# An embedding tower on one core: the gathers' index load moves to GpSimd's queue, and TensorE warms up on zeros

### What is the reference?

```python
e = stack([tbl_f[ids[:, f]] for f in range(26)], axis=1)      # 512 x 26 x 128
T = concat([r_dense[:, None, :], e], axis=1)                  # 512 x 27 x 128
Z = einsum('bnd,bmd->bnm', T, T)[:, iu0, iu1]                 # 351 pairs, i < j
h = concat([Z, r_dense], axis=1)
h = maximum(h @ W_top1 + b_top1, 0.0)                         # 512 x 512
h = maximum(h @ W_top2 + b_top2, 0.0)                         # 512 x 256
y = h @ W_top3                                                # 512 x 1
```

### What was edited?

GpSimd issues the load of `idx` on its own queue, as its first instruction; SyncE no longer does. VectorE first writes a tile `warm` of zeros, and the warm-up matmuls read it; TensorE waits for `ident` after them.

```diff
+        warm = sb("warm", [P, P])
...
+        warm_zero = sem("warm_zero")
...
         @block.sync
         def _(sp):
-            sp.dma_start(idx[:, :, :], ids).then_inc(ids_in, 16)
             sp.dma_start(raw[:, 0, 0:HEAD, :], small[0][:, 0:HEAD, :]).then_inc(head_in, 16)
...
         @block.gpsimd
         def _(pool):
+            pool.dma_start(idx[:, :, :], ids).then_inc(ids_in, 16)
             pool.memset(ident[:, :], 1.0).then_inc(id_zero, 1)
...
+            pe.wait_ge(warm_zero, 1)
+            for n in range(WARM):
+                pe.matmul(pT[0][:, 0, :], warm[:, :], warm[:, :], start=True, stop=True)
             pe.wait_ge(id_done, 1)
-
-            for n in range(WARM):
-                pe.matmul(pT[0][:, 0, :], ident[:, :], ident[:, :], start=True, stop=True)
...
+            dve.memset(warm[:, :], 0.0).then_inc(warm_zero, 1)
             dve.memset(zT[:, :, :, :], 1.0)
```

### Where does the old version spend its time?

How to read it: one execution, slowest core, us unless ns; L and a number is a source line. 1 busy time by engine, 2 the same in 40 slices (tenths; PEclk the granted TensorE clock), 3 DMA queues, 4 the chain that set the end, 5 groups by cost and what they waited for, 6 DMA issues and landing times.

```text
span 106.6 us, 2528 instructions
## 1 busy us (share of the span) xinstructions
PE 100.8 (95%) x1015; PEld 71.1 (67%) x1019; DVE 73.5 (69%) x191; ACT 45.4 (43%) x109; POOL 62.6 (59%) x72
## 2 busy tenths in 40 slices
PE   4989999999999999999999999999899979998991
PEld 4834445454545444546996668999799959996790
DVE  5199999999999999999924950059705970069601
ACT  4280677260513321321708916099209951196020
POOL 2177777777777777777777777777777730000000
PEclk9999999999999999999999999999999999999999
DMA  1999968374745658992221122121121110000000
GB/s 27 227 325 402 366 238 263 87 188 158 232 128 129 228 144 235 368 331 75 62 55 51 49 52 55 49 75 52 51 55 49 52 49 6 0 6 0 0 0 1
DMA packets 6796, 13.12 MB, mean 123 GB/s; under 512 B 1904, under 2 KB 4080, under 8 KB 6784
## 3 DMA queue, kind: packets, MB, share of 16 engines
q1 hardware_dynamic: 4560, 8.56, 24.1%
q0 software_dynamic: 2080, 4.26, 14.9%
q10 hardware_dynamic: 144, 0.13, 1.0%
HBM read 12.95 MB, written 0.00 MB: 121 GB/s over the span
## 4 chain that ended last, share of the span: by engine, by line
POOL 56%; issue 19%; PE 11%; DMA 6%; ACT 4%; POOLq 1%; DVE 0%; DVEq 0%
POOL rows L237 56%; PE pZ L308 4%; DMA idx<-ids 4%; ACT zT L488 3%; PE pT L337 3%; DMA rows<-tbl,idx 2%; PE pG L354 2%; POOLq L81 1%; PE pH L354 1%; PE pG L345 1%; PE pH L327 0%; PE pG L327 0%; DVE h L468 0%; ACT h L516 0%; PE pT L251 0%
## 5 line engine op out<-in xcount | busy, mean ns | idle before, releaser
L237 POOL DMA_INDIRECT rows<-tbl,idx x65 | 61.8, 951 | 23.0 <-issue 19.5
L442 DVE TENSOR_SCALAR hot<-ids_all,row_s 128x512 bf16<-128x512 int16 x78 | 25.3, 393 | 2.3 <-DMA ids_all<-ids_small 2.3
L488 ACT ACTIVATE vec<-pZ 128x512 f32<-128x512 f32 (+1 forms) x8 | 10.4, 1304 | 28.4 <-PE pZ L285 28.4
L488 ACT ACTIVATE zT<-pZ 30x96 f32<-30x96 f32 x64 | 15.4, 241 | 16.3 <-PE pZ L308 15.5
L451 DVE COPY_PREDICATED zT<-take_s,pZ 32x96 f32<-32x96 int32 x16 | 4.2, 263 | 22.2 <-ACT zT L488 21.8
L308 PE MATMUL pZ<-vec 128*64 128x54 f32 x512 | 15.8, 223 | 0.3 <-DVE zT L456 0.3
L308 PEld LDWEIGHTS pZ<-vec 128*64 128x64 f32 x512 | 15.3, 138 | 1.1 <-ACT vec L488 0.7
L275 PE MATMUL pZ<-hot,raw 128*128 128x512 bf16 x61 | 15.0, 379 | 0.7 <-DVE hot L442 0.3
L280 PE MATMUL pZ<-hot,rest 128*128 128x512 bf16 x63 | 15.1, 379 | 0.1
L285 PE MATMUL pZ<-hot,low 128*128 128x512 bf16 x64 | 15.1, 379 | 0.0
L453 DVE COPY_PREDICATED zT<-take_s,pZ 30x96 f32<-30x96 int32 x48 | 12.5, 260 | 0.9
(11 more groups left out here) (53 smaller groups left out, 77.6 us busy)
## 6 DMA issues: line engine op xcount, KB each, us to landing
raw<-small SPq DMA_DIRECT2D x9, 512.0 KB, 4.1
ids_all<-ids_small SPq DMA_DIRECT2D x9, 128.0 KB, 4.6
rows<-tbl,idx POOLq DMA_INDIRECT x65, 3.2
w1z_s<-w1z SPq DMA_DIRECT2D x1, 768.0 KB, 6.6
w_s<-w SPq DMA_DIRECT2D x1, 512.0 KB, 7.3
raw<-small SPq DMA_DIRECT2D x1, 384.0 KB, 4.4
dnT<-dense SPq DMA_DIRECT2D x1, 256.0 KB, 6.0
w1d_s<-w1d SPq DMA_DIRECT2D x1, 256.0 KB, 5.4
```

Of the source, the lines that this page charges most:

```text
L237: pool.indirect_dma_start(rows[:, t, f, :], None, tables[f], bass.IndirectOffsetOnAxis(ap=idx[:, t, f:f + 1], axis=0)).then_inc(got[t][c], 16)
L442: dve.tensor_scalar(hot[:, n % RING, :], ids_all[:, o, :], row_s[:, k:k + 1], None, ALU.is_equal).then_inc(hot_done, 1)
L488: return act.activation(to, of, ACT.Copy)
```

### How fast was the old version?

| what | value |
|---|---|
| time, median of 3 runs | 108.06 us (107.83 to 108.4) |
| the profiled execution | 108.36 us, its span 106.6 us |
| TensorE busy | 100.8 us (95%) |
| VectorE busy | 73.5 us (69%) |
| GpSimd busy | 62.6 us (59%), of it 61.8 us in the 65 gathers |
| TensorE's granted clock | full speed in all 40 slices of the span |

### What did the forecast say?

The prediction took the indices' landing, through GpSimd's gathers, to bound the kernel, with at most 0.68 us to win. Only the earlier landing counted, the rest cancelling: 108.06 - 0.45 = 107.6 us, range 107.1 to 108.3 us.

### Faster or slower?

Slower: a run takes 4.3% more time than it did.

| what | before | after |
|---|---|---|
| time, median (range) | 107.94 us (107.66 to 108.4), 4 runs | 112.52 us (112.26 to 113.23), 4 runs |
| ratio, 95% interval | 1 | 1.043 (1.040 to 1.046) |
| the profiled execution, its span | 108.36 us, 106.6 us | 112.37 us, 110.6 us |
| mean granted TensorE clock | 1.0 | 0.985 |

The account below looks back on a forecast made before the run.

Parts of the forecast that it names:

- the landing of the indices sets the end: Whole kernel: GpSimd's back-to-back gathers start at the indices' landing; the last, at 87.86 us, releases TensorE's last transposes.
- The bound on what could be won: TensorE's last transposes: it stands still there for 0.68 us, so at most that can come off.
- the warm-up and the later `ident` and `row_s` cost nothing: Start: ident and row_s come about 1 us later; VectorE still waits until 4.96 us, the warm-up still runs 3.78 us.
- the price of the index load on GpSimd's queue: Start: issued at 0.80 us, the load lands at about 4.2 us instead of 4.67, 0.45 us gained.
- matters little: Start, SP queue: first raw loads leave 0.43 us earlier, with little effect because the one-hot tiles set the pace.
- The other side: Start: raw loads crowd ids_all or index load; VectorE or gathers start 0.6 us later, 108.7 us; slower by over 0.5%: 0.11.

### Why was the prediction wrong?

**The main cause.** On GpSimd's queue the index load is no longer the first work of the DMA engines; the raw loads are, and the indices land at 6.36 us instead of 4.67. With that load alone put back as SyncE's first, and the new warm-up kept, the kernel took 107.76 us, a ratio of 0.998 (0.996 to 1.001) to before. So all of the 4.3% hangs on the load's place. In the two profiled spans it came to 4.0 us (4.58 us between the medians, as the kernel before was profiled in an execution 0.42 us above its median), in three parts:

- The indices land late: the first gather starts at 6.63 instead of 4.94 us, 1.69 us. Of this 0.53 us is the start of the load (1.34 against 0.81 us; why GpSimd starts its DMA that much later is open) and 1.16 us its longer way. With SyncE's loads held back until the indices had landed, the same GpSimd load took 2.57 us instead of 5.02, so the other loads beside it make it long. Whether GpSimd's queue comes off worse among them is not settled: third on SyncE's own queue, behind the two loads of the first small table, the index load took 4.11 us in a single execution. The sizes vary as well: as SyncE's first load it took 3.86 and 3.15 us in two profiled executions, on GpSimd's queue beside the other loads 4.99 to 5.15 us in four, each of another kernel.
- The first gather meets the first fp32 subtraction with which VectorE splits a small table, and takes 2.04 instead of 1.14 us, 0.90 us. With that subtraction held until the first gather was through, the first gather took 1.03 us and the second, which now met the subtraction, 1.90.
- After the longer wait TensorE's granted clock falls to half from about 91 to 94 us, and the work on the last tile takes 1.54 us longer. With matmuls on zeros in the gap the clock stayed full and the kernel took 110.76 instead of 112.52 us.

The first two, less 0.17 us that other gathers took more before, are the 2.42 us by which the last gather starts later; with 0.04 us more in its landing, they are the 2.46 us by which the last transpose does.

**What held.** That the landing of the indices sets the end through an unbroken row of gathers was right. The bound on what could be won, 0.68 us, was not put to the test, as nothing was won; it fits that TensorE reached its last transposes at 86.02 us, as before (86.11), and only waited there longer. That the warm-up and the later `ident` and `row_s` cost nothing was right as well: the warm-up on zeros alone left the time unchanged, and in the changed kernel VectorE began at the same 4.96 us.

**The step that failed** is the price of the index load on GpSimd's queue, the one term of the sum: "I estimate about 4.2 us in the rush of the start, so 0.45 us gained". The landing measured 6.36 us. Of the 2.16 us between, 0.54 us is the start, which was put at 0.80 us, where GpSimd's memset stood, and came at 1.34 us. The rest is the way. It was sized from a gather of 2.49 us, the last one, with the DMA engines nearly idle around it (a share of 0.13 from 86 to 88 us), and then raised by under one microsecond. The queue's price on quiet engines was nearly right: 2.57 us when little else was under way. The surroundings were not: the trace of the kernel before had the gathers of the first 16 us at 4.8 us from issue to landing in the median, and 1.34 + 4.8 would have given 6.1 us. The change itself had cleared the way for SyncE's raw loads. The sentence that their leaving 0.43 us earlier "matters little" looked at who consumes them and not at who shares the DMA engines with them.

That term was not all. Had the sum taken the 1.69 us by which the gathers start later, it would have given 108.06 + 1.69 = 109.75 us, still 2.77 us under the measured 112.52. It put two things at nothing: a change in the length of the gathers, where the first grew by 0.90 us, and what a longer wait does to TensorE's clock, which cost 1.54 us.

The Trainium skill, DMA: Bandwidth & Descriptors, section "Issuing engines are not separate DMA queues", says that DMAs of the sync, scalar and gpsimd queues run on the same 16 DMA engines and interleave. The traces agree: 5.02 us beside SyncE's loads, 2.57 us without them.

**The other side** that the prediction named, raw loads that crowd the index load, is what happened, but it was priced at 0.6 us and 108.7 us in all. It had the direction and lacked the same two follow-ups, which together cost more than the late landing did (2.44 against 1.69 us).

### What carries over to other kernels?

Price a moved load by rows of the stretch in which it will run, and ask what it was ahead of: the first place was worth more here than 1 us (with the load third on the same queue the gathers started 1.15 us later), and a small load on which a long serial chain hangs should keep it. A delay at the head of such a chain arrives whole at its end, and there it can cost twice, once as a wait and once more as a halved clock on the work behind the wait. An otherwise idle engine's queue isn't a free way into shared DMA engines.

### What did the hardware show that was not expected?

- A gather of GpSimd that meets an fp32 subtraction of VectorE (both inputs in SBUF) can stand still until it ends: eight gathers in six kernels took 1.65 to 2.46 us instead of the usual 0.94 to 1.15, each ending 0.8 to 1.0 us behind the subtraction. It is not only the first gather; with SyncE's loads held back until the indices had landed it was the fourth, as the timeline shows:

  ```profile
  7.62 1.23 DVE L434 TENSOR_TENSOR rest<-raw 128x1024 f32<-128x1024 f32 x1 [2.07 <-DMA raw<-small]
  ...
  8.02 1.65 POOL L240 DMA_INDIRECT rows<-tbl,idx  x1 [0.31 <-issue]
  ```

  The length goes with the moment of the start. Each table takes two such subtractions; in the eight traces every gather that started between 0.06 and 1.01 us after the start of a table's first one, ten of them, ended 0.81 to 0.91 us behind its end. None that started 0.00 to 0.02 us after one was stretched: in the changed kernel the one at 11.48 us, 0.01 us after a subtraction, took 0.95 us, and there the subtraction was 1.27 us long instead of 1.22. The Trainium skill, SBUF — State Buffer, section "Who interferes with whom", says that a VectorE instruction with two SBUF inputs contends with a GpSimd instruction that reads SBUF, and that the second to issue blocks. The run that moved the subtraction agrees in the main: the stretch went with it from the first gather to the second. Two first gathers that started ahead of the subtraction and were stretched all the same, by 0.19 us with the index load third on SyncE's queue and by 0.40 us with the subtraction delayed by a memset, don't fit the order of issue as the trace shows it; a second gather that started 0.25 us ahead, in the kernel before, took 0.94 us.
- The clock fell after TensorE had waited 2.50 us, done three transposes and waited 0.67 us more. After a wait of 3.06 us, with the index load third on SyncE's queue, it fell before the three transposes ran. After 1.14 and 0.71 us, with the subtraction held until the first gather was through, it stayed full in the profiled execution, though one of four executions of that kernel had a mean clock of 0.985 and took 112.43 us. The kernel before has the fall too at times: one of the seven executions measured beside the kernel with the delaying memset had a mean clock of 0.984 and took 110.78 us.
